# A gated scan: the next span's opening sum made inside the last block, and the normalisation spread over the steps

## The edit

The tiled products of the next span's opening sum are made in the last four steps of the last block, from all rows but that block's, and turned into the two gate banks that are free and two others. The last block's own rows, once turned, are multiplied by a widened matrix of their edges (`cross`) straight into the same banks. The addition of kept rows moves to GpSimd, two halves per block; the statistics stay on VectorE and the normalisation moves to ScalarE, each one or two blocks later and spread over that block's steps. The last block of all is normalised on its own at the end. The gate banks swap sides from span to span.

```diff
+            def cross(span, q):
+                pe.wait_ge(cross_ready, span * FOUR * FOUR)
+                for g in range(NG):
+                    one = nc.tensor.matmul(
+                        ps[:, opening(span)[q], :].rearrange("p (b g i) -> p g b i", g=NG, i=SPAN)[:, g],
+                        h_nm[:, BLOCKS - 1, g, :], cross_mat(span, q)[:, g], start=False, stop=True, skip_group_check=True)
+                one.then_inc(opened, 1)
...
+                if span:
+                    pe.wait_ge(h_nm_ready, 2 * span * BLOCKS)
+                    for q in range(NG):
+                        cross(span, q)
+                    for chunk in (0, 4, 1, 5, 2, 6, 3, 7):
+                        gates_of_x(span * BLOCKS, chunk, (R[side(span, 0)], Z[side(span, 0)]))
+                    pe.wait_ge(sums_ready, span + 1)
...
+                    if not last and n > SPAN - BASE_AT + 1:
+                        turn_ahead(span + 1, n - SPAN + BASE_AT - 2)
...
+                    if not last and p == BLOCKS - 1 and s >= BASE_AT:
+                        pe.wait_ge(rows_in, block * 16 + 16)
+                        pe.wait_ge(h_nm_ready, 2 * block)
+                        pe.wait_ge(span_cut, (span + 1) * S + 2 * (s - BASE_AT + 1))
...
+                        tiled(span + 1, s - BASE_AT, (TURN, CORR)[s % 2])
+                if not last:
+                    turn_ahead(span + 1, NG - 2)
                 turn_block(span, BLOCKS - 1)
+                if not last:
+                    turn_ahead(span + 1, NG - 1)
```

ScalarE, GpSimd and VectorE within the steps:

```diff
+            widened = {1: {s: (s,) if s < 4 else (8 + s,) for s in range(S)}, 2: {0: (4, 5), 1: (6, 7)}, 3: {0: (8, 9), 1: (10, 11)}}
+            normalised = {3: (0, 1), 4: (2,), 5: (3,)}
...
+                    if ahead_of:
+                        for b in widened.get(p, {}).get(s, ()):
+                            widen(span + 1, b)
+                    if block > 1:
+                        for g in normalised.get(s, ()):
+                            normalise(block - 2, g)
+                    if ahead_of and n > SPAN - NG:
+                        take_tiled(span + 1, n - SPAN + NG - 1)
...
+                    if s == 0 and block > 1:
+                        reciprocal_root(block - 2)
+                    if s in (4, 5) and block:
+                        add_kept(block - 1, s - 4)
+                    if span + 1 < P // SPAN:
+                        for part in cuts.get(n, ()):
...
+                            cut_edges(nc, adj_span, adj, keep, span + 1, part, span_cut)
...
+            def norm_step(block, s):
+
+                if s == 2 and block > 1:
+                    shifts(block - 2)
+                if s == 5 and block:
+                    measure(block - 1, (0, 1))
+                if s == 6 and block:
+                    measure(block - 1, (2, 3))
+                if s == 7 and block:
+                    gather(block - 1)
...
                         nc.vector.scalar_tensor_tensor(out=near_z, in0=gate_column(Z, span, n), scalar=1.0,
                                                        in1=coef(n, 0, 1).squeeze(1), op0=ALU.subtract, op1=ALU.mult,
                                                        reverse0=True).then_inc(near_z_ready, 1)
+                        norm_step(span * BLOCKS + p, s)
                         dve.wait_ge(early_ready, step)
```

More of the change, by code:

```diff
@@ L1549, in gated_scan @@
         rstd = sb("rstd4", [P, BLOCKS, NG])
-        spare = sb("spare4", [P, 1])
+        shift = sb("shift4", [P, BLOCKS, NG])
+        crossing = sb("crossing", [P, P // SPAN - 1, NG, SPAN])
         hc = sb("hc3", [P, 2, B])
@@ L1561, in gated_scan @@
         BASE = (TURN, OWN)
+        LAST = P // S - 1
         FOUR = P // SPAN
@@ L1574, in x_par, with side, gate_column, opening @@
             return x_near[:, n % 2, 1]
-        def gate_column(banks, n):
+        def side(span, p):
+            return (span + p) % 2
+        def gate_column(banks, span, n):
             p, s = divmod(n, S)
-            return ps[:, banks[p % 2], s * B:(s + 1) * B]
+            return ps[:, banks[side(span, p)], s * B:(s + 1) * B]
+        def opening(span):
+            free = 1 - side(span, 0)
+            return R[free], Z[free], C, CORR
+        def cross_mat(span, q):
+            at = (span - 1) * SPAN + q * S
+            flat = base_rows[:, 1] if q == FOUR - 1 else x_fm[:, at:at + S, :].rearrange("p n b -> p (n b)")
+            return flat.rearrange("p (g b i) -> p g b i", g=NG, i=SPAN)
         bias_ready = sem("bias_ready")
@@ L1632, in by_node, with load_kept, store @@
                 return rows.rearrange("n (b g) d -> n b (g d)", g=NG)
[L1634 to L1645, removed]
-            sp.wait_ge(kept, 16 * 8)
-            load_kept(0)
+            def load_kept(block):
+                sp.dma_start(result[:, block % BLOCKS].rearrange("p g d -> p (g d)"),
+                             by_node(x_kept[block * S:(block + 1) * S])).then_inc(kept_in, 16)
+            def store(block):
+                sp.dma_start(by_node(out[block * S:(block + 1) * S]),
+                             result[:, block % BLOCKS].rearrange("p g d -> p (g d)")).then_inc(stored, 16)
+            sp.wait_ge(kept, 16 * 8)
+            for block in range(BLOCKS):
+                load_kept(block)
+            for span in range(P // SPAN - 1):
+                rows, nodes = slice((span + 1) * SPAN - S, (span + 1) * SPAN), slice((span + 1) * SPAN, (span + 2) * SPAN)
+                sp.dma_start(keep[rows, nodes], dram["identity"][0:S, SPAN:2 * SPAN]).then_inc(crossing_in, 16)
+                sp.dma_start(crossing[:, span], dram["adj_nm"][rows, :, nodes].rearrange(
+                    "s (b g) i -> (s b) g i", g=NG)).then_inc(crossing_in, 16)
             for span in range(P // SPAN):
@@ L1651, in _ @@
                     block = span * BLOCKS + p
[L1653 to L1656, removed]
+                    if block < LAST:
+                        sp.wait_ge(h_nm_ready, 2 * (block + 1))
+                    if span + 1 < P // SPAN:
+                        sp.wait_ge(base_done, (span + 1 + p // (BLOCKS - 1)) * NG)
+                        sp.dma_start(by_node(X[block * S:(block + 1) * S]),
+                                     h_nm[:, p].rearrange("p g d -> p (g d)")).then_inc(rows_in, 16)
                     if p == 0 and span + 1 < P // SPAN:
@@ L1666, in _ @@
                         load_coefs(sp, near_coefs, coefs, block + 2, coefs_in)
[L1667 to L1670, removed]
+                    if block > 1:
+                        sp.wait_ge(normed, (block - 1) * NG)
+                        store(block - 2)
+                        if block + 2 < P // S:
+                            sp.wait_ge(stored, (block - 1) * 16)
+                            load_kept(block + 2)
+            sp.wait_ge(normed, LAST * NG)
+            store(LAST - 1)
+            sp.wait_ge(normed_last, 1)
+            store(LAST)
+            sp.wait_ge(stored, (LAST + 1) * 16)
+            sp.wait_ge(rows_in, (P // S - BLOCKS + 1) * 16)
         @block_of_engines.scalar
@@ L1683, in lay_rows, with widen, normalise @@
                                    ps[:, TURN, half * 2 * P:(half + 1) * 2 * P]).then_inc(h_nm_ready, 1)
+            def widen(span, b):
+                q, at = divmod(b, FOUR)
+                nc.scalar.activation(cross_mat(span, q)[:, :, at], crossing[:, span - 1], ACT.Copy,
+                                     scale=same_graph[:, b, 0:1]).then_inc(cross_ready, 1)
+            def normalise(block, g):
+                part = result[:, block % BLOCKS, g]
+                at = block % BLOCKS
+                act.wait_ge(shift_ready, block + 1)
+                nc.scalar.activation(part, part, ACT.Identity, bias=shift[:, at, g:g + 1],
+                                     scale=rstd[:, at, g:g + 1]).then_inc(normed, 1)
@@ L1685, in _ @@
+            act.wait_ge(bias_ready, 1)
+            act.wait_ge(crossing_in, 16 * 2 * (P // SPAN - 1))
             for span in range(0, P // SPAN):
[L1687 to L1690, removed]
+                ahead_of = span + 1 < P // SPAN
                 for n in range(SPAN):
                     p, s = divmod(n, S)
-                    turn = span * SPAN + n + 1
+                    block, turn = span * BLOCKS + p, span * SPAN + n + 1
@@ L1724, in _, with add_kept, reciprocal_root @@
             builds = {p * S + s + half: (pair, half) for (p, s), pair in when.items() for half in range(2)}
+            cuts = {S + 6: (0,), 3 * S + 1: (1,), 3 * S + 2: (2,), 3 * S + 3: (3,), 3 * S + 4: (4,), 3 * S + 5: (5,),
+                    3 * S + 6: (6, 7)}
+            def add_kept(block, half):
+                groups, at = slice(2 * half, 2 * half + 2), block % BLOCKS
+                alone(pool, consts["identity_in"])
+                pool.wait_ge(kept_in, 16 * (block + 1))
+                alone(pool, consts["identity_in"])
+                pool.wait_ge(h_nm_ready, 2 * block + half + 1)
```

(140 more changed lines are left out.)

91 lines of the change are left out of this document (40 added, 51 removed).

## What the kernel has to compute

```python
d = jnp.sum(adj, axis=-1)
dinv = jnp.where(d != 0, 1.0 / jnp.where(d != 0, d, 1.0), 0.0)
norm_adjT = jnp.swapaxes(adj, 1, 2) * dinv[:, :, None]
def step(h, i):
    x = jnp.take(h_e, i, axis=1)
    row = jnp.take(norm_adjT, i, axis=1)
    x_par = jnp.einsum('bj,bjd->bd', row, h)
    iou = x @ W_ioux.T + b_ioux + x_par @ W_iouh.T + b_iouh
    r, z = jnp.split(iou, 2, axis=1)
    r, z = (jax.nn.sigmoid(r), jax.nn.sigmoid(z))
    hc = jnp.tanh(x @ W_coux.T + b_coux + x_par * r @ W_couh.T + b_couh)
    h_new = z * x_par + (1.0 - z) * hc
    h = jax.lax.dynamic_update_slice(h, h_new[:, None, :], (0, i, 0))
    return (h, None)
h_out, _ = jax.lax.scan(step, h_e, jnp.arange(n))
...
x = _layernorm(x + h_out, axis=-1)
```

## The kernel as it stood

| | |
|---|---|
| median of 3 runs | 1158.76 us (1157.07 to 1159.28) |
| the profiled execution's own time | 1161.37 us |
| its span | 1159.6 us |
| busy PE, DVE, ACT, POOL | 86%, 74%, 44%, 47% |
| granted TensorE clock, mean | 0.923 |

### One profiled run, no edit

The page is one execution under the profiler, slowest core; times in us unless marked ns, Lnnn a source line. Parts: engine busy times, 40 slices in busy tenths (PEclk is TensorE's granted clock), DMA queues, the critical chain, the costliest instruction groups (busy, mean ns, idle before and its releaser), DMA issues. The chain is left out here.

```text
span 1159.6 us, 24642 instructions
## 1 busy us (share of the span) xinstructions
PE 998.6 (86%) x8413; PEld 656.4 (57%) x8413; DVE 856.1 (74%) x2855; ACT 505.2 (44%) x1254; POOL 546.6 (47%) x809
## 2 busy tenths in 40 slices
PE   8999999999999999995949972589868878986883
PEld 4565656565565656563737862456545645654551
DVE  3667777777777787776456999577887887788886
ACT  3444444444444444443316767533424423342441
POOL 2233534333343534343016655655736745573662
PEclk9999999999999999997988995586999988699997
DMA  5012110202011110100003005405443352544331
GB/s 166 3 40 61 39 41 17 74 10 74 20 56 32 38 44 15 57 15 10 14 29 54 2 14 189 186 3 125 119 143 106 76 141 75 120 116 142 70 79 48
DMA packets 74543, 77.22 MB, mean 67 GB/s; under 512 B 30705, under 2 KB 52529, under 8 KB 73905
## 3 DMA queue, kind: packets, MB, share of 16 engines
q1 hardware_dynamic: 73553, 75.14, 24.3%
q10 hardware_dynamic: 864, 0.49, 0.1%
HBM read 60.03 MB, written 11.38 MB: 62 GB/s over the span
## 5 line engine op out<-in xcount | busy, mean ns | idle before, releaser
L456 POOL TENSOR_TENSOR zh<-z,h 128x512 f32<-128x512 f32 x64 | 96.7, 1510 | 218.4 <-ACT z L391 218.4
L595 DVE TENSOR_TENSOR n<-n,z 128x512 f32<-128x512 f32 x80 | 71.6, 895 | 51.5 <-ACT n L401 51.2
L585 DVE SCALAR_TENSOR_TENSOR n_pre<-ps,b_hh,r 128x512 f32<-128x512 f32 x80 | 59.6, 745 | 65.4 <-ACT r L389 65.4
L389 ACT ACTIVATE r<-ps,b_rz 128x512 f32<-128x512 f32 x80 | 55.0, 687 | 118.5 <-PE ps L731 118.4
L1750 POOL TENSOR_TENSOR hn<-hn,far 128x256 f32<-128x256 f32 (+7 forms) x116 | 87.9, 758 | 13.0 <-DVE hn L1840 13.0
L391 ACT ACTIVATE z<-ps,b_rz 128x512 f32<-128x512 f32 x80 | 55.0, 687 | 82.3 <-PE ps L735 82.3
L1695 ACT ACTIVATE ps<-ps,bias 128x64 f32<-128x64 f32 x128 | 37.2, 290 | 106.4 <-PE ps L1896 106.4
L686 PEld LDWEIGHTS ps<-h,w_hh 128*128 128x128 f32 x256 | 48.6, 190 | 61.2 <-issue 61.2
L731 PE MATMUL ps<-agg_sb,w_both 128*128 128x512 f32 x160 | 83.0, 600 | 0.0
L733 PE MATMUL ps<-agg_sb,w_both 128*128 128x512 f32 x160 | 81.7, 592 | 0.0
L735 PE MATMUL ps<-agg_sb,w_both 128*128 128x512 f32 x160 | 81.7, 592 | 0.0
(11 more groups left out here) (228 smaller groups left out, 2525.1 us busy)
## 6 DMA issues: line engine op xcount, KB each, us to landing
coefs<-near_coefs SPq DMA_DIRECT2D x16, 320.0 KB, 6.8
coefs<-near_coefs SPq DMA_DIRECT2D x16, 288.0 KB, 7.0
h_in<-in_x_fm SPq DMA_DIRECT2D x16, 256.0 KB, 3.9
x_rows<-in_x_nm SPq DMA_DIRECT2D x16, 256.0 KB, 4.1
adj<-in_adj_nm SPq DMA_DIRECT2D x16, 256.0 KB, 3.0
X<-in_x_nm SPq DMA_DIRECT2D x8, 512.0 KB, 4.0
inverse_fm<-inverse_by_node SPq DMA_DIRECT2D x4, 1024.0 KB, 9.2
coefs<-near_coefs SPq DMA_DIRECT2D x16, 256.0 KB, 6.9
```

The source lines that it names most:

```text
L456: nc.gpsimd.tensor_tensor(zh[:, s, :], z[:, s, :], src[:, s, :], ALU.mult).then_inc(zh_ready, 1)
L585: nc.vector.scalar_tensor_tensor(out=n_pre[:, s, :], in0=ps[:, HN[s], :], scalar=b_hh[:, 2:3], in1=r[:, s, :], op0=ALU.add, op1=ALU.mult). ...
L595: nc.vector.tensor_tensor(n[:, s, :], n[:, s, :], z1[:, s, :], ALU.mult).then_inc(n_scaled, 1)
```

## Measured

Change in run time: -1.1%.

The kernel after takes 1144.82 us (median of 5 runs, 1142.49 to 1150.21) against 1158.72 us before (median of 5): the ratio is 0.9893 with a 95% interval of 0.9866 to 0.9920, 13.9 us off. The profiled execution is the slowest of the five (1150.21 us; its span is 1148.4 us), so its stretches together are some 5 us longer than those of the median.

The account below looks back on a forecast made before the run. The prediction took a serial chain as the bound: 32 steps per span, about 2.5 us each, with step-free gaps between spans. Its sum was 1158.8 - 39 (gaps and tail) + 22 (steps) = 1142 us, range 1122 to 1157.

Parts of the forecast that it names:

- three gaps shrink from 17.3 us each to 6 to 7 us: Between spans: additions, statistics, roots, normalisation and tiled products mostly leave the three gaps, giving back about 32 us.
- the tail loses three of four blocks' work: After the last step: one block stays instead of four, saving three roots and three quarters of additions and statistics, about 7 us.
- the 39 forecast: Gaps between spans and the tail after the last step: a gain of 39 us from about 32 and about 7.
- the steps pay 22 us: In the steps: work moved there costs fifteen blocks 1.5 us each, 22 us.
- VectorE's statistics, moments and shift cost 1.0 us in each of 15 blocks: In the steps: these VectorE operations make about 1.5 us per block, of which 1.0 us is taken as paid.
- the 0.13 us between VectorE's operation near_z and its product with the tanh: In a step, where the statistics are inserted: VectorE has only this 0.13 us of slack.
- GpSimd, ScalarE and TensorE together cost 0.5 us per block: In the steps: GpSimd's additions and root, widening, normalisation and tiled products add about 0.5 us per block.
- the strongest way to slower: In the steps: GpSimd's additions and root delay every next step, 2.7 us per block, 41 us, near 1161 us; slower 0.12.

## Looking back

### Why the prediction was right in sum, and where its terms missed

The prediction was 1142 us with a range of 1122 to 1157 us; the kernel took 1144.8 us. The main cause of the gain is that the stretch between two spans (a gap) lost both of its chains at once. One was VectorE's and GpSimd's additions, statistics, roots and normalisation of four blocks; the other was the last rows' transfer to X with the tiled products and turns behind it. From the last tanh of a span to the first of the next it went from 19.9 to 20.3 us down to 10.8 us, 27.6 us in three gaps. With the opening sum made ahead but the normalisation left at the span's end the gaps stayed at 18.5 us and the kernel took 1166.1 us; with the normalisation spread but the opening sum left after the last rows they were 20.8 to 21.7 us and it took 1179.5 us. Each half alone is slower than the kernel before; only together are they faster. In the first case VectorE still had additions, statistics, roots and normalisation ahead of its multiplications; in the second the last rows' transfer to X (7.3 us), the tiled products and turns were still in the way.

Step by step:

- That three gaps shrink from 17.3 us each to 6 to 7 us and give back about 32 us. The mechanism held. Measured from the last new row to the last opening sum a gap is 7.3 us, and from tanh to tanh the three gave 27.6 us. The term was somewhat too large: the gates' products with x (1.8 us) now stand behind the crossing (the last block's rows times their edges) on TensorE, ahead of the first step, and I had left them out. The first tanh comes 2.64 us after the last opening sum (948.32 to 950.96), where it came 1.76 us after it before (1061.94 to 1063.70).
- That the tail loses three of four blocks' work, about 7 us. It lost 9.6 us, from 18.9 to 9.3 us after the last tanh. This term was too small and the gaps' too large, so that gaps and tail together gave 37 us of the 39 forecast; that they come so near is partly luck.
- That the steps pay 22 us. They paid 27.5 us in the profiled execution, which is the slowest of its five. If gaps and tail are the same in the median runs, those paid about 23 us (an estimate: 27.6 + 9.6 - 13.9).
- That VectorE's statistics, moments and shift cost 1.0 us in each of 15 blocks. This is the term that was wrongly divided. With the statistics and moments left out of the steps the kernel took 1147.5 us, no less than the whole change; with only the shift left out, an operation on four elements per partition, it took 1139.7 us, 5.2 us less, and the fourteen intervals that had held a shift were 5.1 us shorter together. I had taken the 0.13 us between VectorE's operation near_z and its product with the tanh, in one step, for the room that VectorE has. It does not measure that: in the kernel before its median is 0.13 us at every place of a block, also where the product starts only 0.14 us behind the tanh. In the sixth and seventh steps, where the statistics went, the product now starts 0.30 us behind near_z (median), 0.17 us more than before. And I had priced the shift by its size: it runs while GpSimd adds far sums, and ends with that. One began at 881.03 and ended at 882.01, while GpSimd's addition ran from 880.87 to 881.99; the median over 15 is 0.81 us, the shortest 0.13 us.
- That GpSimd, ScalarE and TensorE together cost 0.5 us per block, 7.5 us. With GpSimd's additions and roots left out the median fell by 4.8 us, though its interval overlaps that of the change. With the opening's work as the only addition to the steps, these grew by 8.1 us; the turns, 1.16 us each, stand between the gates and the candidate's product. These two alone are more than the 7.5 us, and VectorE's statistics and shift less than the 15 us, so by these prices the two misses partly cancelled in the sum, and that the sum came near is in part luck. But the prices do not add up: with the normalisation spread and the opening as before the steps already grew by 25.6 us, and the opening's work brought that only to 27.5 us. ScalarE's part of the normalisation was never left out alone, so what it costs is not shown.
- That the strongest way to slower is GpSimd on the chain with 2.7 us per block, 41 us in all. It did not come about: leaving its work out moved the kernel to 1140.0 us, not to about 1105.

What stays open is how much of the steps' growth is the clock's. With the opening's products left out of the last blocks the gaps and the last intervals were shorter, but the kernel still took 1145.2 us, at a lower clock in the steps before them (0.50 from 818 to 836 us, 0.81 in the change). No run set the clock by itself.

### What to carry to other kernels

Where a gap between two stages holds two chains side by side, measure both before you shorten one: here the halves cost 7 and 20 us when made alone, and both together gave 14 us. Work that is spread over the steps of a serial loop is paid by its place and not by its size: here the small shift cost 5 us, and for the larger statistics no cost was seen. Look at what the other engines run at that moment, above all a small VectorE operation with two operands in SBUF beside a GpSimd operation. A kernel with some work left out can run at another clock than the one it is compared with (here 0.50 against 0.81 over 18 us) and so hide its own gain; read the intervals with the clock beside them.

### What the hardware showed that I had not expected

A VectorE operation of four elements per partition took up to 0.99 us, and it ended with GpSimd's addition. In the second span's second block the two ran like this (L1839 GpSimd's addition, L1974 near_z, L1907 the shift):

```profile
880.87 1.12 POOL L1839 TENSOR_TENSOR hn<-hn,far 128x448 f32<-128x448 f32 x1 [0.67 <-DVE hn L1969]
880.90 0.23 DVE L1974 SCALAR_TENSOR_TENSOR ps<-ps,coefs 128x64 f32<-128x64 f32 x1
...
881.03 0.98 DVE L1907 SCALAR_TENSOR_TENSOR shift<-mv,rstd 128x4 f32<-128x4 f32 x1
```

All fourteen shifts inside the steps ended 0.01 to 0.03 us behind the addition of GpSimd that was running when they began; the fifteenth, after the last step with GpSimd idle, took 0.13 us. VectorE's near_z, which reads PSUM for one of its operands, took its usual 0.23 us beside the same addition. The Trainium skill, GPSIMD Engine Reference, section Key points, says that GpSimd shares its SBUF interfaces with VectorE and that VectorE instructions with two SBUF inputs contend for them; the trace agrees: the shift reads both mean and root from SBUF and took 0.98 us beside GpSimd, 0.13 us without it.

At half the clock the filler (the matmuls of `keep_busy`) took 1.65 us instead of 0.91 us and held up the gates behind it. Timeline of the kernel after, first a filler at the full clock (1.00 from 953.0 to 954.5) and then a step of the third span's last block at half of it (0.50 from 1024 to 1029):

```profile
953.36 0.91 PE L2049 MATMUL ps<-x_fm,identity 128*128 128x384 f32 x2
...
953.91 0.23 DVE L1866 TENSOR_TENSOR late<-ps,hc 128x64 f32<-128x64 f32 x1
...
954.33 0.29 PE L2022 MATMUL ps<-late,wh 128*32 128x64 f32 x8
```

```profile
1026.43 1.65 PE L2049 MATMUL ps<-x_fm,identity 128*128 128x384 f32 x2
...
1026.97 0.23 DVE L1866 TENSOR_TENSOR late<-ps,hc 128x64 f32<-128x64 f32 x1 [0.21 <-ACT hc L1754]
...
1028.01 0.44 PE L2022 MATMUL ps<-early,wh 128*32 128x64 f32 x8
1028.23 0.44 PE L2022 MATMUL ps<-late,wh 128*32 128x64 f32 x8
```

`late` is ready at 1027.20, the filler ends at 1028.08, and the gate that reads `late` starts at 1028.23, 1.03 us after its operand was ready. In the step at the full clock it started 0.19 us after (954.14 to 954.33), so about 0.8 us of the slow step is the filler's, an estimate from these two. The granted clock of the change's fourth span was 0.73 over its steps; in the run without the shift it was 0.96 there, and the steps of that span took 81.9 instead of 90.1 us, of which the missing shifts explain about 1.5 us by the third intervals.
